# Two transformer layers in one kernel: regrouping GpSimd's gathers in the state space stage and interleaving the last sends with weight scaling

## The edit

In `ssm_pool`, the gathers for the three tiles n + 2 TB to n + 2 TB + 2 were issued in a row after the batch's last decays. Now the second and third group of six each wait for a step of TensorE: the last output product of this batch (`S["out"]`), and the last branch product of the next batch (`S["br"]`). Before the experts, the six weight scalings followed all 24 sends; now two of them follow each eight sends, and the wait for the weights' loads stands ahead of the sends.

```diff
-        def scale_down(pool):
-            for c, (lo, w) in enumerate(FF_CHUNKS):
+        def scale_down(pool, chunks):
+            for c in chunks:
+                w = FF_CHUNKS[c][1]
                 nc.gpsimd.tensor_tensor(fdT[0:w, c, :], fdT[0:w, c, :], down_s[0:w, :], ALU.mult)\
                     .then_inc(F["scaled"], 1)
...
                 if b + 2 < BATCH:
-                    for i in range(RING):
-                        return_pool(pool, n + 2 * TB + i)
+                    return_pool(pool, n + 2 * TB)
+                    pool.wait_ge(S["out"], n + TB)
+                    return_pool(pool, n + 2 * TB + 1)
+                    pool.wait_ge(S["br"], CH * (b + 2))
+                    return_pool(pool, n + 2 * TB + 2)
...
             send_ready(pool, BATCH - 1)
+            loaded(pool, "ffn1")
             for n in range(TB * TOPK):
                 send(BATCH - 1, n)
-            loaded(pool, "ffn1")
-            scale_down(pool)
+                if n % 8 == 7:
+                    scale_down(pool, range(n // 8 * 2, n // 8 * 2 + 2))
             return_early(pool)
```

## What the kernel has to compute

```python
x = x + _L0_attn_ref(_layernorm(x), ...)   # causal attention, 16 heads, low-rank q and kv
x = x + _L0_ffn_ref(_layernorm(x), ...)    # 64 experts, top 6 of each token, and a shared expert
x = x + _L1_attn_ref(_layernorm(x), ...)   # state space layer (Mamba-2), 8 heads, chunked scan
x = x + _L1_ffn_ref(_layernorm(x), ...)    # gated layer, 256 -> 704 -> 256, scales on the weights

def _L0_ffn_ref(...):
    ...
    combine = jnp.sum(jax.nn.one_hot(topk_idx, E) * topk_w[..., None], axis=1)
    h = jax.nn.silu(jnp.einsum('th,eih->tei', x, experts_w1))
    y = jnp.einsum('tei,ehi->teh', h, experts_w2)
    routed_out = jnp.einsum('teh,te->th', y, combine)
    ...

def _L1_ffn_ref(...):
    ...
    out = jnp.einsum('ti,hi->th', hdn, down_w) * down_s
```

## Baseline

| | before |
|---|---|
| median of 3 runs | 1375.88 us (1373.88 to 1382.36) |
| profiled execution | 1380.3 us, its span 1378.5 us |
| TensorE (PE) busy | 1216.1 us, 88% |
| VectorE (DVE) busy | 814.7 us, 59% |
| GpSimd (POOL) busy | 374.3 us, 27% |
| mean granted TensorE clock | 0.947 of full speed |
| chain that ended last | PE 70%, DVE 19%, issue 4%, another core or an unknown queue 3% |
| sends, L1250 | x96, 973 ns each |

### Profiler output for the unedited kernel

One profiled execution on the slowest core, in us unless ns is written; L12 is line 12 of the kernel. 1 busy time (PEld: TensorE's weight loads), 2 busy tenths in 40 slices (PEclk: granted clock), 3 DMA queues, 4 the chain that ended last, 5 costly groups with the idle time before them and its releaser, 6 DMA issues.

```text
span 1378.5 us, 19610 instructions
## 1 busy us (share of the span) xinstructions
PE 1216.1 (88%) x6069; PEld 763.1 (55%) x6069; DVE 814.7 (59%) x2230; ACT 485.4 (35%) x1120; POOL 374.3 (27%) x462
## 2 busy tenths in 40 slices
PE   6799989988998889988959999997566987999988
PEld 3566566555555456556536777774334545555454
DVE  6377767786588667784513433334664673675431
ACT  2456535552555336552201111111331622625310
POOL 0242014350425413351340000123564261311200
PEclk9699999999999999999979999999787998999999
DMA  9999999999700100010336888883212021000000
GB/s 335 413 420 420 420 421 420 420 419 419 306 1 32 62 1 1 5 61 30 108 101 194 272 265 269 272 288 123 68 34 61 0 66 42 13 12 16 0 16 16
DMA packets 86624, 235.76 MB, mean 171 GB/s; under 512 B 9712, under 2 KB 20624, under 8 KB 86288
## 3 DMA queue, kind: packets, MB, share of 16 engines
q1 hardware_dynamic: 68112, 192.80, 37.8%
q0 software_dynamic: 9216, 25.18, 5.6%
q10 hardware_dynamic: 9216, 16.78, 3.2%
HBM read 66.96 MB, written 167.77 MB: 170 GB/s over the span
## 4 chain that ended last, share of the span: by engine, by line
PE 70%; DVE 19%; issue 4%; another core or an unknown queue 3%; ACT 2%; POOL 1%; DMA 1%; ACTq 0%; SPq 0%; DVEq 0%; POOLq 0%
PE bank L554 6%; PE bank L580 4%; PE bank L1379 4%; PE bank L563 4%; PE bank L1401 4%; PE bank L1640 3%; PE bank L1646 3%; PE bank L1657 3%; DVE negmax L907 3%; DVE r L918 3%; PE bank L644 3%; PE bank L1410 2%; PE bank L1364 2%; PE bank L1388 2%
## 5 line engine op out<-in xcount | busy, mean ns | idle before, releaser
L554 PE MATMUL bank<-r 128*128 128x512 f32 (+3 forms) x512 | 186.6, 448 | 10.3 <-ACT spent L411 5.9
L749 ACT ACTIVATE r<-bank,negmax 128x128 f32<-128x128 f32 (+3 forms) x256 | 135.0, 528 | 164.3 <-DVE negmax L907 151.4
L907 DVE TENSOR_REDUCE negmax<-bank 128x1 f32<-128x128 f32 (+3 forms) x256 | 123.7, 484 | 67.7 <-PE bank L555 65.5
L563 PE MATMUL bank<-tables,r 128*128 128x128 f32 x640 | 121.8, 291 | 33.9 <-DVE r L918 32.7
L1018 POOL TENSOR_TENSOR r<-r,tables 128x256 f32<-128x256 f32 x56 | 41.1, 733 | 353.9 <-ACT r L716 348.3
L563 PEld LDWEIGHTS bank<-tables,r 128*128 128x128 f32 x640 | 72.7, 145 | 95.2 <-DVE r L918 63.8
L1250 POOL DMA_INDIRECT sent<-r,slots x96 | 93.4, 973 | 113.1 <-ACT r L749 48.8
L918 DVE TENSOR_SCALAR r<-r,rrow 128x128 f32<-128x128 f32 (+3 forms) x256 | 109.4, 428 | 0.3
L1488 DVE COPY r<-bank 128x512 f32<-128x512 f32 x64 | 41.2, 686 | 115.6 <-PE bank L1410 68.7
L554 PEld LDWEIGHTS bank<-r 128*128 128x128 f32 x512 | 79.8, 196 | 29.3 <-issue 18.1
L927 DVE COPY late<-bank 128x256 f32<-128x256 f32 (+1 forms) x128 | 60.4, 472 | 26.9 <-PE bank L563 24.6
(11 more groups left out here) (280 smaller groups left out, 2429.3 us busy)
## 6 DMA issues: line engine op xcount, KB each, us to landing
sent<-gath SPq DMA_DIRECT2D x8, 16384.0 KB, 88.8
r<-waT_dram SPq DMA_DIRECT2D x64, 304.0 KB, 3.4
r<-sent SPq DMA_DIRECT2D x64, 256.0 KB
sent<-r ACTq DMA_DIRECT2D x64, 256.0 KB
w2buf<-wcT_dram SPq DMA_DIRECT2D x64, 48.0 KB, 3.7
r<-w_o_dram SPq DMA_DIRECT2D x1, 2048.0 KB, 21.6
sent<-gath SPq DMA_DIRECT2D x2, 1024.0 KB, 56.9
out_dram<-x SPq DMA_DIRECT2D x4, 512.0 KB, 3.0
```

What stands on the lines that cost most here:

```text
L554: nc.tensor.matmul(at[:, 0:n], QT[g % 2][:, h, i * P:(i + 1) * P], KT[:, 0:n], start=True, stop=False)
L563: last = nc.tensor.transpose(bank[TRANS[u % 2]][:, j * P:(j + 1) * P], prob[:, u % 4, j * P:(j + 1) * P], ident)
L749: nc.scalar.activation(prob[:, u % 4, 0:(i + 1) * P], score_bank(g, u)[:, 0:(i + 1) * P], ACT.Exp, bias=negmax[:, u:u + 1], scale=1.0, acc ...
L907: nc.vector.tensor_reduce(negmax[:, u:u + 1], score_bank(g, u)[:, 0:(i + 1) * P], axis=AX.X, op=ALU.max, negate=True).then_inc(A["max"], 1)
```

## On the chip

Faster: a run takes 2.3% less time than it did.

The kernel after takes 1346.58 us (median of 10 runs, 1342.92 to 1350.71) where before takes 1376.19 us (median of 10, 1371.47 to 1386.26): ratio 0.9772, 95% interval 0.9745 to 0.9799, so 29.6 us or 2.3% faster. The profiled execution after took 1344.62 us, 2 us under its median; that of before, 1380.3 us, lay 4 us over its own, so the two traces differ by more (35.7 us of span) than the medians.

A forecast was written before the change was run, and what follows sets the result against it. The prediction took TensorE as the busiest engine, stopped by GpSimd's unbroken runs of indirect transfers. From 1375.9 us it took 15 for the gathers and 4 for the sends, giving 1357 us, range 1344 to 1373.

The forecast's parts named there:

- The stops of 7.6 and 13.4 us would go: State space stage, first and second batch: TensorE's stops during unbroken runs of 18 gathers vanish, 21 us in all.
- Six gathers would be too few to bring a stop: State space stage: the 6 gathers left at the old place end before a stop could begin, so cost nothing.
- The twelve postponed gathers would bring back 3 us in each of two batches: Next batch's branch: twelve gathers nearly back to back over about 15 us cost some 3 us per batch.
- A gain of 15 us from the gathers: State space stage: 21 us of stops go, some 3 us return in each of two batches, leaving 15 us.
- A gain of 4 us from the sends: Before the experts: scalings break the 24 sends' 13.33 us stop, but the last send comes about 3 us later.
- The way to the other side: Twelve gathers stop TensorE like the 18, six cost a few us, sends end 3 us later: 1383 us; no separate chance.

## Afterwards

### Why the prediction came out as it did

**Main cause of the outcome.** While GpSimd issues indirect transfers one after another without a break, increments of TensorE's semaphores come late, for products that end 7 to 19 us into the run or later. In the kernel before, with runs of 18 gathers (23 to 24 us) and of 24 sends (30 us), they came up to 17.86 us behind the end that the profile gives for the matmul, and VectorE, ScalarE and then TensorE itself stood still. The change breaks these runs, but for the first 18 gathers of the state space stage, and the time falls from 1376.19 to 1346.58 us. Two pauses of 1.3 to 2.3 us in each later run of 18, at its old place, took the kernel from 1378.65 to 1357.30 us; gathers of a quarter of the bytes or of half the rows, unbroken, left it at 1376.5 and 1376.8 us (before: 1376.1) with stops of 7.4 to 7.5 and 13.7 us. So for the gathers it is the unbroken run, not the data or the rows. For the sends this is argued from the same late increments (17.86 us before, at most 2.35 after): the break was not tried apart from the scalings' new place.

**The stops of 7.6 and 13.4 us would go: right.** Neither is in the trace after. With the regrouped gathers alone the kernel took 1350.95 us, against 1378.65, with the stops before the experts still there. That the run of gathers, not its data, holds the engines was read from coincidence; the runs with pauses, with fewer bytes and with fewer rows confirm it. "Holds the engines" was too broad: in the kernel before no increment of VectorE or ScalarE came over 1 us late from 640 us on.

**Six gathers would be too few to bring a stop: right.** After the change no piece of the kind "another core or an unknown queue" follows either group of six left at the old place, and no piece of "issue" over 1 us.

**The twelve postponed gathers would bring back 3 us in each of two batches: mis-sized.** They brought none back in the first and 1.99 us in the second. Postponing helps in itself: with all 18 postponed in one run, stops of only 3.50 and 4.88 us came back, and the kernel took 1362.76 us where before took 1378.65.

**A gain of 15 us from the gathers: too small.** In the trace it is 23.7 us. Stops of 21.1 us went and 2.0 came in. The prediction counted the stops alone and left out the slower products behind them: in each of the two batches the first eight output products after the stop took 3.78 us at a granted clock of 0.50 (1.2 GHz); the same eight of the first batch take 1.99 us after the change, at 1.00. The first batch gained 10.3 us, 2.7 more than its stop of 7.64, and 1.8 of the 2.7 are these eight products.

**A gain of 4 us from the sends: the term that was mis-sized most in proportion.** From the first send to the first expert product the kernel now takes 47.85 us where it took 60.33, 12.5 us less; with the sends' part alone the kernel took 1361.54 us, 17.1 us less than before. The prediction took only 4 us off a 13.3 us stop, with a last send that comes 3 us later. The last send did come later (705.70 where 703.61). But the chain before had two such pieces in a row there, 11.29 and 13.33 us, and TensorE stood idle for 16.18 us in one stretch; after the second group of eight sends VectorE now waits 2.84 us and TensorE 2.16. What ends the stretch now is the last send and the landing of the sorted rows.

In sum 19 us were forecast and 29.6 came; both parts were too small, that of the sends by a factor of three. The mechanism was right and the sizes were not.

**The way to the other side**, the twelve stopping TensorE as the 18 did, to 1383 us, did not occur: 1.99 us is what it came to.

On reading the trace: the Trainium skill, page "Perfetto Trace Analysis", section "Tensor Engine Instruction (MATMUL, LD_WEIGHTS)", says that the end of a matmul in the profile is estimated from its size, and that the semaphore is updated once PSUM has acknowledged all bytes of the result. This case fits that: in the kernel before 913 of 973 updates lie within 0.2 us of the given end, but one lies 17.86 us behind it, and TensorE's busy rows show nothing of that. For the same reason the trace can't tell for certain whether a product's last bytes or only its increment was late; TensorE went on with later products while such an increment was missing (one product that ended at 688.9 us was reported at 703.56, and TensorE worked until 695.46).

The Trainium skill, page "SBUF — State Buffer", section "Who interferes with whom", says of the ports that "PE and ACT never wait on anyone". No run here measures a wait at a port. ScalarE's increments came at most 1 us late from 640 us on, TensorE's up to 17.86 us, so GpSimd's transfers did cost TensorE time here, by whatever way.

### What to carry to other kernels

Where a chain shows time without an instruction, compare the semaphore's increment with the end of its producer, and look for a long run of indirect transfers on GpSimd over the same time. Breaking each run of 18 into groups of six, with 1.3 to 2.3 us of other GpSimd work between them, was worth most of what breaking and moving it was worth here (1357.30 us against 1350.95, with intervals that overlap); work that has to be done anyway, as the scalings between the sends, can serve. Moving the whole run behind the batch's last output product, unbroken, was worth less (1362.76 us). Thinning the transfers did nothing.

### What was not expected of the hardware

- The late increments begin some way into a run: in batch 1 of before the run starts at 1120.75 us and the first late product ended at 1131.17; among the sends, started at 674.52, the first increment that came over 4 us late belongs, by its count, to a product that ended at about 687.2 us; of eight sends in a row, started at 457.63, it was a product that ended at 464.72. They end soon after the run: the last ones came 0.9 and 3.0 us after the last gather was issued there, and 3.9 to 4.2 us after the last send. Length alone doesn't settle it: eight sends in a row (10 us) brought an increment 4.5 us late, the postponed twelve (16 us) at most 3.10.
- They are not the same in every execution. The first run of 18 gathers, alike in all these kernels, cost the chain 6.4 us in the trace before and 5.8 in that after. It brought no late increment in the traces of three runs: that of the gathers' regrouping alone, that of the paused gathers and that of a quarter of the bytes.
- Other GpSimd work than indirect transfers, unbroken for as long, was not tried. Nor was the issuing told apart from the landing: each transfer adds 16 to a semaphore when it lands, with a quarter of the bytes or half the rows too. What in the chip delays the increments stays open.
